# Spreading the next pair's attention tiles over both hops of a Chebyshev graph layer

**Profiler page.** One profiled execution on the slowest core, in us unless ns is written; L12 is line 12 of the kernel. 1 busy time (PEld: TensorE's weight loads), 2 busy tenths in 40 slices (PEclk: granted clock), 3 DMA queues, 4 the chain that ended last, 5 costly groups with the idle time before them and its releaser, 6 DMA issues.

```text
span 899.8 us, 14853 instructions
## 1 busy us (share of the span) xinstructions
PE 852.8 (95%) x6083; PEld 796.7 (89%) x6083; DVE 568.6 (63%) x1381; ACT 293.7 (33%) x596; POOL 162.5 (18%) x210
## 2 busy tenths in 40 slices
PE   5999999988999879899999999999999999999996
PEld 5989999977888669899999999999999888888885
DVE  3657588878799678878777877643333433425654
ACT  4241725344243333433533353343014222210000
POOL 1225334131141320023002200210010000002222
PEclk9999999989999999999999999999999999999999
DMA  9332324033365271120012000000590000292023
GB/s 297 90 129 95 137 99 142 25 118 116 110 220 187 95 236 28 66 71 1 24 49 71 1 1 2 1 1 1 145 231 1 1 1 1 69 253 54 18 77 93
DMA packets 74131, 75.50 MB, mean 84 GB/s; under 512 B 3728, under 2 KB 64464, under 8 KB 73040
## 3 DMA queue, kind: packets, MB, share of 16 engines
q1 hardware_dynamic: 66032, 51.29, 19.3%
q0 software_dynamic: 6592, 23.07, 7.3%
q10 hardware_dynamic: 1440, 0.20, 0.1%
HBM read 50.34 MB, written 24.22 MB: 83 GB/s over the span
## 4 chain that ended last, share of the span: by engine, by line
PE 70%; DVE 19%; ACT 6%; DMA 2%; issue 2%; POOL 0%; ACTq 0%; POOLq 0%; DVEq 0%
PE ring L717 14%; PE ring L741 10%; PE ring L778 10%; PE ring L616 9%; PE att L667 8%; PE ring L681 6%; DVE r_plain L1298 4%; DVE r_plain L1301 4%; PE ring L687 3%; DVE unwanted_plain L1279 3%; PE ring L753 2%; PE ring L764 2%; ACT xq L1038 1%; PE ring L625 1%; ACT r_plain L988 1%
## 5 line engine op out<-in xcount | busy, mean ns | idle before, releaser
L717 PE MATMUL ring<-r,at_hi 128*128 128x256 f32 x1024 | 191.8, 288 | 0.0
L717 PEld LDWEIGHTS ring<-r,at_hi 128*128 128x128 f32 x1024 | 159.0, 192 | 0.0
L717 PE MATMUL ring<-r,at_lo 128*128 128x256 f32 x512 | 145.0, 283 | 0.0
L667 PE MATMUL att<-h_ext_plain,r_plain 128*128 128x129 f32 x1024 | 124.4, 278 | 8.3 <-ACT r_plain L988 8.0
L667 PEld LDWEIGHTS att<-h_ext_plain,r_plain 128*128 128x128 f32 x1024 | 119.4, 193 | 11.6 <-ACT r_plain L988 6.8
L988 ACT ACTIVATE r_plain<-r_plain,e_d 128x1024 f32<-128x1024 f32 x64 | 72.9, 1148 | 96.2 <-DVE r_plain L1301 96.2
L717 PEld LDWEIGHTS ring<-r,at_lo 128*128 128x128 f32 x512 | 97.9, 191 | 0.0
L616 PE MATMUL ring<-r,at_hi 128*128 128x256 f32 x512 | 94.3, 286 | 0.0
L681 PE MATMUL ring<-at_hi,r 128*128 128x512 f32 x256 | 84.3, 404 | 2.9 <-DVE r L1333 2.9
L1279 DVE CUSTOM_DVE_ANT_0 unwanted_plain<-r_plain 128x1024 bf16<-128x1024 bf16 x64 | 81.9, 1280 | 1.5
L741 PE MATMUL ring<-at_hi,r 128*128 128x512 f32 x256 | 82.2, 395 | 0.4
(11 more groups left out here) (140 smaller groups left out, 1408.4 us busy)
## 6 DMA issues: line engine op xcount, KB each, us to landing
r_plain<-shift_row SPq DMA_DIRECT2D x8, 1024.0 KB, 4.8
square_kept<-r POOLq DMA_DIRECT2D x32, 256.0 KB, 3.5
xq<-in_x_dram SPq DMA_DIRECT2D x8, 512.0 KB, 7.2
r_plain<-in_adj_dram SPq DMA_DIRECT2D x8, 512.0 KB, 10.1
transposed_kept<-at_hi POOLq DMA_DIRECT2D x8, 512.0 KB, 3.9
transposed_kept<-at_lo POOLq DMA_DIRECT2D x8, 512.0 KB, 4.6
r_plain<-dst_row SPq DMA_DIRECT2D x8, 512.0 KB, 4.4
r_plain<-in_adj_dram POOLq DMA_DIRECT2D x8, 512.0 KB, 4.5
```

The source lines that it names most:

```text
L667: last = nc.tensor.matmul(att[:, k0, k * (D + 1):(k + 1) * (D + 1)], pt(g)[:, (b0 + k) * P:(b0 + k + 1) * P], h_ext[:, b % S, jb, :], star ...
L717: nc.tensor.matmul(ring[:, b, 0:S * D], a[:, jb, ib * P:(ib + 1) * P], z(hop, lo)[:, jb, :], start=(jb == 0 and n == 0), stop=False)
```

**Starting point.**

| what | value |
|---|---|
| median of 3 runs | 899.55 us (899.39 to 899.78) |
| profiled execution | 901.65 us, span 899.8 us, granted TensorE clock 0.989 |
| TensorE busy (PE) | 852.8 us, 95% |
| VectorE busy (DVE) | 568.6 us, 63% |
| ScalarE busy (ACT) | 293.7 us, 33% |
| GpSimd busy (POOL) | 162.5 us, 18% |
| `attend` L667, two tiles in the chain | 3.57 us |
| one row of a hop in the chain: L717, then L687 | 2.87 us + 0.45 us |
| four units of transposes L697 in the chain | 1.75 us |
| `norm1` L995, `norm2` L1038, on ScalarE | 3.17 us each |
| copy for the last layer L1047; weight copy L1062 | 1.90 us; 0.61 us |
| `roots1` on GpSimd, four steps | 0.20, 0.20, 1.74, 0.39 us |

**Task.**

```python
# _L1: attention
h = jnp.einsum('bnf,fo->bno', x, w)
e = jax.nn.leaky_relu(e_src[:, :, None] + e_dst[:, None, :], negative_slope=0.2)
e = jnp.where((a > 0)[None, :, :], e, -jnp.inf)
out = jnp.einsum('bij,bjo->bio', jax.nn.softmax(e, axis=-1), h)
# _L2: Chebyshev, called with A1 = A2 = adj, ORDERS = 2
x1 = jnp.einsum('bnf,nw->bwf', x0, A)
x2 = 2.0 * jnp.einsum('bnf,nw->bwf', x1, A) - x0
out = jax.nn.relu(x @ Theta1 + bias)     # x: X and the hops, stacked
# between the layers
x = _layernorm(x + _L0_gnn_ref(x, adj, ...), axis=-1)
x = _layernorm(x + _L1_gnn_ref(x, adj, ...), axis=-1)
x = _layernorm(x + _L2_gnn_ref(x, adj, adj, ...), axis=-1)
x = _layernorm(x + _L3_gnn_ref(x, adj, adj, ...), axis=-1)
```

**Modification.** Before, tiles 8 to 15 stand in pairs behind rows 4 to 7 of the first hop. Now each of rows 4 to 7 of the first hop has one, and so has each of rows 0 to 3 of the second hop (keys 8 to 11). On VectorE `attended` of the second batch comes after the fourth `chebyshev` instead of before the first, and the three score tiles of the pair after that stand behind `chebyshev` 4, 5 and 6 instead of 3, 4 and 5. On ScalarE `norm1` of the first batch comes ahead of the exponentials of tiles 13 to 15.

```diff
-        HOP_TILES = {0: (3, 4), 1: (5, 6), 2: (7,), 4: (8, 9), 5: (10, 11), 6: (12, 13), 7: (14, 15)}
+        HOP_TILES = {0: (3, 4), 1: (5, 6), 2: (7,), 4: (8,), 5: (9,), 6: (10,), 7: (11,), 8: (12,), 9: (13,), 10: (14,),
+                     11: (15,)}
...
                 for ib in range(NB):
                     cheb_row(p, 1, ib)
+                    if more:
+                        for t in HOP_TILES.get(NB + ib, ()):
+                            attend(base + t)
...
                 if more:
                     norm1(S * p + S)
+                    for r in range(NB, 2 * NB):
+                        for t in HOP_TILES.get(r + 1, ()):
+                            expo(base + t)
                     norm1(S * p + S + 1)
...
                 for ib in range(NB):
-                    if more and ib == 0:
+                    if more:
+                        for t in HOP_TILES.get(NB + ib + 1, ()):
+                            scores(base + t)
+                    chebyshev(p, ib)
+                    if more and ib == 3:
                         attended(S * p + S + 1)
                         attended_stats(S * p + S + 1)
-                    chebyshev(p, ib)
-                    if p + 2 < PAIRS and 3 <= ib < 6:
-                        scores(base + S * NB + ib - 3)
+                    if p + 2 < PAIRS and 4 <= ib < 7:
+                        scores(base + S * NB + ib - 4)
```

**After the run.** Run time went up by 1.5%.

| | before | after |
|---|---|---|
| median | 899.66 us (899.39 to 903.31, 4 runs) | 914.64 us (912.29 to 915.74, 4 runs) |
| ratio | | 1.0153, 95% interval [1.0121, 1.0186] |
| span of the profiled execution | 899.8 us | 913.9 us |
| granted clock over the span | 0.989 | 0.977 |
| TensorE busy | 852.8 us | 857.9 us |

What follows compares the result with a forecast made beforehand. The prediction took TensorE to bound the stage. New waits of 2 x 5.0 and 2.5 us, less 1.5 us won in the first hop, made +11 us: 910.5 us, range 904.5 to 914.5.

Steps and rivals of the forecast that it cites:

- The wait at the first two borders: At two borders between pairs: first copy at T + 21.8, TensorE through at T + 16.8, a new wait of 5.0 us.
- The third border: At the last border between pairs: norm1, norm2, copies and GpSimd's power steps in series add an estimated 2.5 us.
- The 17.5: At the third border: the serial chain ends about T + 17.5 us, against T + 15 for TensorE.
- The gain in the first hop: First pair's first hop: of 5.3 us of TensorE waits for exponentials, 1.5 us counted as won.
- The sum: Whole kernel: 2 x 5.0 + 2.5 - 1.5 = +11 us; slower given a chance of 0.92.

Runs made afterwards that it cites:

- the first comparison: The changed kernel against the kernel before, 4 runs each: ratio 1.0153 [1.0121, 1.0186], median 914.64 us against 899.66 us.
- the second +11.1 us: The same changed kernel, no further edit, measured again against the kernel before, beside the kernel with filled waits: ratio 1.0123 [1.0101, 1.0144], median 914.39 us.

**Why the forecast of +11 us had the waits right and left out 4 us of clock.**

The main cause of the slowdown is a serial tail on VectorE and ScalarE that lost its cover. Behind a pair's last attention tile come the attention result with its statistics, updates and the next pair's score tiles on VectorE, then an exponential, norm2 and a copy on ScalarE, 21.7 us in all, and TensorE has work of its own for only 16.8 us, now that four bare rows (rows of the second hop without a tile behind them) are left instead of eight. It waited 4.9 us at each of two borders between pairs and 1.8 us at the third, 11.7 us against 0.5 us before. With norm2 alone taken out of that tail the waits were 1.9, 1.9 and 0 us and the ratio to the kernel before fell from 1.0153 to 1.0028.

Point by point:

- **The wait at the first two borders: right.** Forecast was a first copy 21.8 us after the last tile and a wait of 5.0 us, worked out from the durations of the kernel before; it came after 21.7 us, with a wait of 4.9 us, both times. The tail's durations could be carried over because VectorE waits for no other engine in it: from 410.84 to 427.78 us it works in one series, so the order of updates and score tiles within it did not matter. With only two tiles moved to the second hop, six bare rows behind them and the result and score tiles correspondingly earlier on VectorE, the waits for the copies were 0.5 us in all, as before the change, and the ratio 0.9997.
- **The third border: right in kind, a little too high.** Forecast 2.5 us, measured 1.8 us. The chain went as said, through the roots on GpSimd, norm1, norm2 and the two copies, and reached the first product 16.8 us after the last tile's end instead of 17.5; TensorE was through at 15.0, as forecast. The 17.5 does not come out of the forecast's own terms: result and statistics 4.8, roots 2.5, norm1 and norm2 6.4, and copies of 1.9, 0.6 and 0.5 us add up to 16.7 us, a wait of 1.7.
- **The gain in the first hop: near, but not settled.** Forecast 1.5 us, a share of 5.3 us of waits that was guessed and not worked out. The waits for exponentials fell from 8.0 to 6.4 us in one trace of the changed kernel and to 7.7 us in the other; by the position of pair 2's first products 1.7 and 1.5 us were won.
- **The sum: it left out a term, the clock.** The forecast priced a wait by its length alone and the work behind it at full speed. But in the two waits of 4.9 us the granted clock fell from 1.00 to 0.50 (2.4 to 1.2 GHz), and the first eight products took 3.78 us instead of 2.05 and the tile behind them longer too: 2.4 us behind the first border and 1.9 us behind the second. The positions of the next layers' first products show it: with the waits they account for 3.0, 7.1 and 3.7 us of delay, 13.8 of the 14.1 us by which the span grew. With the waits filled by unused products the same instructions took 2.05 us at a clock of 1.00, and from the first products of pair 2 to those of pair 4 the kernel needed 4.3 us less in one pair of traces and 4.4 us less in another. The median fell from 914.4 to 910.9 us on one chip, by 3.5 us, though the intervals of the two ratios overlap.
- **The number is nearer than its terms.** The forecast had 12.5 us of new waits and 1.5 us won; the trace has 11.2 us of new waits, 1.7 us won and 4.3 us of slow work, 13.8 us in all. By the ratio the first comparison gives +13.8 us (913.4 us) and the second +11.1 us, the forecast's own figure, though its missing term was there in that trace too; that match is luck. The median of 914.64 us lies just above the forecast's 904.5 to 914.5, and 913.4 us inside it.

The page "TensorE: Matmul & The Clock Gate" of the Trainium skill, section "HAM oscillation — how this bites in real kernels", says that a long enough idle wait throttles TensorE again, so that the next block of work starts cold. The trace agrees: 0.50 after each of the two waits of 4.93 us, and 1.00 throughout after the one of 1.81 us. By that rule a forecast wait of 5 us called for a term for slower products behind it, or for a reason to leave it out.

The page "Perfetto Trace Analysis" of the Trainium skill, section "Tensor Engine Instruction (MATMUL, LD_WEIGHTS)", calls VectorE's and ScalarE's execution queues strict first-in, first-out. The trace agrees: the copy of the transposes stood 3.08 us behind a norm2 with which it shares no data, although its transposes had long been made, and started right after the exponential once norm2 stood elsewhere (428.68 against 432.01 us).

What stays open: how much of the clock's 4.3 us comes back in the measured time of the whole kernel. The time of the unchanged kernel moved between 899.3 and 905.6 us from run to run, with a granted clock of 0.981 to 0.989 over the span; that spread is larger than the term in question, and its cause was not looked into.

**What to carry to other kernels.**

Spreading a producer's work evenly over a bounded stage moves its last item later, and everything that must follow that item loses the cover behind it. Before moving, add up the serial tail from the last item to the first instruction of the next stage, on every engine queue it shares, and compare it with the work that the bottleneck engine has left; here the room was eight bare rows, four were too few by 4.9 us, and six were still enough with the tail that went with them. A wait of TensorE is to be priced together with the work behind it: here 4.9 us of waiting cost about 7 us, while 1.8 us of waiting cost no more than itself.

**What the runs showed of the hardware.**

At the borders between pairs an idle stretch of 4.93 us took TensorE's granted clock from 1.00 to 0.50 each of the four times in two traces, and the idle stretches of 1.81 or 1.85 us left it at 1.00. Twenty otherwise useless fp32 products of 128x128 in the long stretch (4.63 us) held it at 1.00: the real work began at the same 432.54 us and the products of pair 4 came 4.3 us sooner. The whole kernel's median was 3.5 us lower than without them on the same chip, with overlapping intervals.
